# A four-layer graph network: layer 3's relu tile of six graphs transposed and in pairs, with new orders

### What does this kernel compute?

```python
def _layernorm(x, axis=-1, eps=1e-05):
    m = jnp.mean(x, axis=axis, keepdims=True)
    v = jnp.var(x, axis=axis, keepdims=True)
    return (x - m) / jnp.sqrt(v + eps)
...
        def hypergraph_conv(x, adj, W, b):
            N, C, _ = adj.shape
            H = (adj != 0).astype(x.dtype)
            w = adj.reshape(N, -1)[:, :C]
            xw = jnp.einsum('ncd,hd->nch', x, W)
            Dn = jnp.einsum('nce,ne->nc', H, w)
            Dn = jnp.where(Dn > 0, 1.0 / Dn, 0.0)
            Be = H.sum(axis=1)
            Be = jnp.where(Be > 0, 1.0 / Be, 0.0)
            m = Be[:, :, None] * jnp.einsum('nce,nch->neh', H, xw)
            out = Dn[:, :, None] * jnp.einsum('nce,neh->nch', H, m)
            return out + b
...
        h = jax.nn.relu(hypergraph_conv(x, adj, W1, b1))
        h = layer_norm(h, gamma, beta)
        y = hypergraph_conv(h, adj, W2, b2)
        return y + x
    x = _layernorm(x + _L0_gnn_ref(x, adj, adj, ...), axis=-1)
    x = _layernorm(x + _L1_gnn_ref(x, adj, ...), axis=-1)
    x = _layernorm(x + _L2_gnn_ref(x, adj, ...), axis=-1)
    x = _layernorm(x + _L3_gnn_ref(x, adj, ...), axis=-1)
```

### What does the change do?

For graphs 0 to 5, layer 3 goes by pairs. `mx` writes both graphs of a pair into one bank. The first product is turned round: W1 is the stationary operand and both graphs' columns move, so that the tile comes out with the 512 features on the partitions (in four chunks) and 256 nodes in the free dimension. The bank holds two chunks, so it is done in two halves. b1 becomes a bias of the relu, from a column that is loaded and transposed once. The tile needs no transpose before W2. The mean over the features comes from two more columns of `w2_s`, which hold 1/512; the mean square comes from a square on ScalarE, a sum of four chunks on VectorE and a small matmul per graph (`moments`), and three small operations on VectorE give the variance (`varh`). Graphs 6 and 7 keep the old form. The lists of all engines and the list of loads are new, and seven matmuls of ones (`keep_warm`) stand near the start of TensorE's list.

```diff
-        "qk@0 v_bias scores@0 v@0 qk@2 probsT0@0 probsT1@0 wa Dn0 scores@1 ctx@0 v@2 o@0 scores@2 gram probsT0@1 probsT1@1 bW sT@0",
...
-        "y2@3 h@2 y1@5 x2T@4 o@7 y3@0 sT@6 u@4 hW@1 v2@4 hT@2 x2T@5 ax@6 s2@4 mx@3 u@5 y3@1 y2@4 sT@7 y1@6 v2@5 h@3 s2@5 ax@7 hW@2",
...
+        "qk@0 keep_warm@0 scores@0 v_bias keep_warm@1 v@0 gram scores@1 bias2 probsT1@0 probsT0@0 qk@2 v@2 wa ctx@0 scores@2 Dn0 probsT0@1 probsT1@1 o@0",
...
+        "mx@0 v2@2 sT@4 o@5 s2@2 hA@0 y2@2 ctx@6 ax@4 probsT1@7 x2T@3 hB@0 y1@4 u@3 probsT0@7 sT@5 o@6 v2@3 hWA@0 s2@3 hWA@1 hWB@0",
+        "y2@3 ctx@7 ax@5 sT@6 x2T@4 hWB@1 moments@0 u@4 y1@5 v2@4 ax@6 mx@2 s2@4 o@7 y3@0 y1@6 y2@4 x2T@5 hA@2 y3@1 u@5 hB@2 v2@5 sT@7",
...
-    "x0T0 bias0 cols bias1 wqa wqb wk wv adj0 x0T1 rows w1l wo adjT wqk2 x0T3 x0_0 adj w2 x0T2 wv2 w1 x0_2",
+    "x0T0 wqa wqb wk bias0 bias1 cols wv adj0 wqk2 wo w1l x0T1 adj adjT x0T2 rows wv2 w1 x0_0 b1 x0T3 w2 x0_2",
...
+        PAIRED = GRAPHS - 2
+        hrel_pairs = (wqk_raw[:, :].rearrange("p m c f -> p (m c) f"), w2_raw[:, :])
+        hrel = w2_raw[:, :].rearrange("p (r c) f -> p r (c f)", r=2)
+        h_square = w1_raw[:, :].rearrange("p c (h k) -> p (c h) k", h=2)
+        square_sum = sb("square_sum", [128, 2 * N])
+        hs_flat = sb("hs", [128, 4 * KH * N], F32R)
+        hs = hs_flat[:, :].rearrange("p (r l c n) -> p r l c n", r=2, l=2, c=KH)
+        hs_pair = hs_flat[:, :].rearrange("p (l c n) -> p l c n", l=2, c=KH)
+        h_moments, mean_square, raw_var = (sb(n, [128, 2]) for n in ("h_moments", "mean_square", "raw_var"))
...
+            nc.gpsimd.memset(w2_s[:, 0, :, DIM:].bitcast(F32), 1.0 / HID)
+            nc.gpsimd.memset(w2_s[:, 1, :, DIM:].bitcast(F32), 0.0)
...
+            def rstdh(g):
+                if g >= PAIRED:
+                    return rstd_of("h", g)
+                r = g % 2
+                pool.wait_ge(signal("varh"), g + 1)
+                if g > 1:
+                    pool.wait_ge(signal("z3"), g - 1)
+                nc.gpsimd.tensor_tensor(rstd["h"][:, r:r + 1], vareps["h"][:, r:r + 1], minus_half[:, :], ALU.pow).then_inc(signal("rstdh"), 1)
...
+                pair, count = g // 2, 2 if g < PAIRED else 1
+                pe.wait_ge(signal("normed3"), g + count)
+                pe.wait_ge(signal("M"), QUADS if g == 0 else g // 4 + 1)
...
+                elif pair:
+                    pe.wait_ge(signal("relu"), 4 * pair)
+                    pe.wait_ge(signal("moments"), pair)
+                for j in range(count):
+                    for c in range(KD):
+                        at = DIM * j + 128 * c
+                        last = nc.tensor.matmul(b_mx(g)[:, at:at + 128], x3[:, (g + j) % 2, 128 * c:128 * c + 128], M[:, g + j, :], start=True, stop=True)
+                last.then_inc(signal("mx_written"), count)
+            def h_half(g, half):
+                pair = g // 2
+                pe.wait_ge(signal("mx_low"), g + 2)
+                pe.wait_ge(signal("w1_low"), 4)
+                if half:
+                    pe.wait_ge(signal("relu"), 4 * pair + 2)
+                for f in (2 * half, 2 * half + 1):
+                    last = split_terms(b_mx(g)[:, DIM * (f % 2):DIM * (f % 2) + DIM], lambda l, c: w1_s[:, l, c, 128 * f:128 * f + 128],
+                                       lambda r, c: mxs[:, 0:2, r, c, :], KD)
+                last.then_inc(signal("h_written"), 1)
+            def moments(g):
+                pair = g // 2
+                pe.wait_ge(signal("relu"), 4 * pair + 4)
+                pe.wait_ge(signal("square_sum"), pair + 1)
+                for j in range(2):
+                    last = nc.tensor.matmul(b_mx(g)[:, j:j + 1], square_sum[:, N * j:N * j + N], mean_col[:, :], start=True, stop=True)
+                last.then_inc(signal("moments_written"), 1)
+            def hW_half(g, half):
+                pair, own, dst = g // 2, slice(N * (g % 2), N * (g % 2) + N), ps[:, 2 + g % 2, 0:DIM + 2]
+                pe.wait_ge(signal("h_high"), 2 * pair + half + 1)
+                if half == 0:
+                    pe.wait_ge(signal("w2_low"), KH)
+                    pe.wait_ge(signal("masked1"), GRAPHS)
+                    if g > 1:
+                        pe.wait_ge(signal("res4"), g - 1)
+                for l, r in ((0, 0), (0, 1), (1, 0)):
+                    if l:
+                        pe.wait_ge(signal("h_low"), 2 * pair + half + 1)
+                    for c in (2 * half, 2 * half + 1):
+                        last = nc.tensor.matmul(dst, hs_pair[:, l, c, own], w2_s[:, r, c, :], start=(l == r == half == 0 and c == 0), stop=(l == 1 and c == KH - 1))
+                if half:
+                    last.then_inc(signal("z3_written"), 1)
...
+            def keep_warm(k):
+                for _ in range(KEEP_WARM[k]):
+                    nc.tensor.matmul(ps[:, 7, 0:N], ones_r[:, :].bitcast(F32), ones_r[:, :].bitcast(F32), start=True, stop=True)
...
+                pe.wait_ge(signal("loaded_b1"), 16)
+                nc.tensor.matmul(bank(6, DIM + 2), ones_r[:, :], bias_rows[:, BV2], start=True, stop=True)
+                nc.tensor.transpose(ps[:, 6, 2 * DIM - KH:2 * DIM], b1_rows[0:KH, :], ident[0:KH, 0:KH]).then_inc(signal("bank6_written"), 1)
...
+                if g < PAIRED:
+                    act.wait_ge(signal("mx_written"), g + 2)
+                    if g:
+                        act.wait_ge(signal("h_written"), g)
+                    nc.scalar.activation(mxs[:, :, 0], b_mx(g).rearrange("p (j c k) -> p j c k", j=2, c=KD), ACT.Copy).then_inc(signal("mx_high"), 2)
...
+            def relu_half(g, half):
+                pair = g // 2
+                act.wait_ge(signal("v2_bias"), 1)
+                if pair == 0:
+                    act.wait_ge(signal("qk_written"), 2)
+                    act.wait_ge(signal("wq_low"), 1)
...
+                act.wait_ge(signal("h_written"), 2 * pair + half + 1)
+                for f in (2 * half, 2 * half + 1):
+                    nc.scalar.activation(hrel_pairs[pair % 2][:, f], b_mx(g)[:, DIM * (f % 2):DIM * (f % 2) + DIM], ACT.Relu, bias=b1_col[:, f:f + 1]).then_inc(signal("relu"), 1)
...
+            def high_half(g, half):
+                pair, own = g // 2, slice(2 * half, 2 * half + 2)
+                act.wait_ge(signal("relu"), 4 * pair + 2 * half + 2)
+                if pair:
+                    act.wait_ge(signal("z3_written"), 2 * pair)
+                nc.scalar.activation(hs_pair[:, 0, own], hrel_pairs[pair % 2][:, own], ACT.Copy).then_inc(signal("h_high"), 1)
...
+            def square_half(g, half):
+                pair, own = g // 2, slice(2 * half, 2 * half + 2)
+                act.wait_ge(signal("relu"), 4 * pair + 2 * half + 2)
+                act.wait_ge(signal("w1_low"), 4)
+                if pair:
+                    act.wait_ge(signal("square_sum"), pair)
+                nc.scalar.activation(h_square[:, own], hrel_pairs[pair % 2][:, own], ACT.Square).then_inc(signal("h_square"), 1)
...
+                if g < PAIRED:
+                    dve.wait_ge(signal("mx_high"), g + 2)
+                    if g:
+                        dve.wait_ge(signal("h_written"), g)
+                    nc.vector.tensor_tensor(mxs[:, :, 1], b_mx(g).rearrange("p (j c k) -> p j c k", j=2, c=KD), mxs[:, :, 0].bitcast(F32), ALU.subtract).then_inc(signal("mx_low"), 2)
...
+            def low_half(g, half):
+                pair, own = g // 2, slice(2 * half, 2 * half + 2)
+                dve.wait_ge(signal("h_high"), 2 * pair + half + 1)
+                if pair:
+                    dve.wait_ge(signal("z3_written"), 2 * pair)
+                nc.vector.tensor_tensor(hs_pair[:, 1, own], hrel_pairs[pair % 2][:, own], hs_pair[:, 0, own].bitcast(F32), ALU.subtract).then_inc(signal("h_low"), 1)
+            def sqsum(g):
+                pair = g // 2
+                dve.wait_ge(signal("h_square"), 2 * pair + 2)
+                if pair:
+                    dve.wait_ge(signal("moments_written"), pair)
+                nc.vector.tensor_reduce(square_sum[:, :], h_square.rearrange("p f n -> p n f"), AX.X, ALU.add).then_inc(signal("square_sum"), 1)
+            def moments(g):
+                dve.wait_ge(signal("moments_written"), g // 2 + 1)
+                if g:
+                    dve.wait_ge(signal("varh"), g)
+                nc.vector.tensor_copy(h_moments[:, :], b_mx(g)[:, 0:2]).then_inc(signal("moments"), 1)
+            def varh(g):
+                r, mean = g % 2, ps[:, 2 + g % 2, DIM:DIM + 1]
+                dve.wait_ge(signal("moments"), g // 2 + 1)
+                dve.wait_ge(signal("z3_written"), g + 1)
+                nc.vector.tensor_scalar(mean_square[:, r:r + 1], mean, mean, None, ALU.mult).then_inc(signal("vector_step"), 1)
+                dve.wait_ge(signal("vector_step"), next_step("vector_step"))
```

(144 more changed lines are left out.)

1 line of the change is left out of this document (removed), and 71 rows, old and new, of the table ORDER.

### What did one profiled run look like?

One profiled execution on the slowest core, in us unless ns is written; L12 is line 12 of the kernel. 1 busy time (PEld: TensorE's weight loads), 2 busy tenths in 40 slices (PEclk: granted clock), 3 DMA queues, 4 the chain that ended last, 5 costly groups with the idle time before them and its releaser, 6 DMA issues.

```text
span 145.6 us, 3825 instructions; the slowest of 8 cores (142.2 to 145.6 us)
## 1 busy us (share of the span) xinstructions
PE 132.3 (91%) x1116; PEld 118.3 (81%) x1116; DVE 116.4 (80%) x484; ACT 89.3 (61%) x291; POOL 84.2 (58%) x150
## 2 busy tenths in 40 slices
PE   7984787999999999999999979999999999999850
PEld 7963776887998889979888949999989899888730
DVE  0534385886986998999999999999999899796881
ACT  4424977799999777878589737406374365435400
POOL 4303357699328626877679966047835585547542
PEclk9999999999999999999999999999999999999996
DMA  3898999910000000000000000000001001011112
GB/s 82 136 126 129 383 273 283 361 76 5 0 5 0 2 0 5 2 2 7 0 0 0 5 0 2 5 0 2 0 0 43 0 0 36 2 41 38 36 36 72
DMA packets 4328, 7.99 MB, mean 55 GB/s; under 512 B 594, under 2 KB 2258, under 8 KB 4308
## 3 DMA queue, kind: packets, MB, share of 16 engines
q1 hardware_dynamic: 4308, 7.75, 19.9%
HBM read 6.70 MB, written 1.05 MB: 53 GB/s over the span
## 4 chain that ended last, share of the span: by engine, by line
PE 49%; POOL 14%; issue 11%; DVE 11%; DMA 8%; SPq 3%; POOLq 1%; DVEq 0%
PE ps L407 22%; DMA w1l_raw<-w_l_dram 8%; DVE probs L1012 4%; PE ps L540 4%; POOL rstd L352 4%; POOL probs L339 3%; SPq L266 3%; PE ps L653 2%; PE ps L463 2%; PE ps L493 2%; PE ps L478 2%; POOL x3b L380 2%; DVE x L1001 2%; POOL vareps L348 2%; PE ps L556 2%
## 5 line engine op out<-in xcount | busy, mean ns | idle before, releaser
L803 ACT ACTIVATE probs<-probs,neg_max 128x128 f32<-128x128 f32 x64 | 24.8, 395 | 2.2 <-DVE neg_max L1017 2.1
L348 POOL TENSOR_TENSOR vareps<-mv,eps 128x1 f32<-128x1 f32 x32 | 7.0, 219 | 26.0 <-DVE mv L996 25.9
L339 POOL TENSOR_TENSOR probs<-probs,rsum 128x512 f32<-128x512 f32 x16 | 16.7, 1050 | 7.2 <-DVE rsum L1024 7.2
L1012 DVE CUSTOM_DVE_ANT_0 probs<-ps,adj_s 128x128 f32<-128x128 f32 x64 | 14.9, 286 | 6.5 <-PE ps L463 5.2
L352 POOL TENSOR_TENSOR rstd<-vareps,minus_half 128x1 f32<-128x1 f32 x32 | 18.6, 580 | 2.5
L990 DVE BATCH_NORM_STATS2 stats<-x 128x6 f32<-128x256 f32 x32 | 13.4, 419 | 0.2
L407 PE MATMUL ps<-w_s,hs 128*128 128x256 f32 x96 | 13.4, 290 | 0.0
L1001 DVE TENSOR_SCALAR x<-x,mv,rstd 128x256 f32<-128x256 f32 x26 | 11.5, 446 | 1.5 <-POOL rstd L352 1.4
L407 PE MATMUL ps<-w_s,mxs 128*128 128x512 f32 x48 | 12.5, 395 | 0.0
L803 ACT ACTIVATION_READ_ACCUMULATOR probs<-probs,neg_max 128x1 f32 x64 | 12.4, 193 | 0.0
L407 PEld LDWEIGHTS ps<-w_s,hs 128*128 128x128 f32 x96 | 12.0, 189 | 0.3
(11 more groups left out here) (157 smaller groups left out, 375.1 us busy)
## 6 DMA issues: line engine op xcount, KB each, us to landing
x0T<-xT_dram SPq DMA_DIRECT2D x4, 256.0 KB, 10.0
w_raw<-w_dram SPq DMA_DIRECT2D x2, 512.0 KB, 12.1
out_dram<-x SPq DMA_DIRECT2D x8, 128.0 KB, 1.9
x<-x_dram SPq DMA_DIRECT2D x1, 768.0 KB, 13.9
wvo_raw<-wvo_dram SPq DMA_DIRECT2D x2, 256.0 KB, 9.3
adjT_s<-adjT_dram SPq DMA_DIRECT2D x1, 512.0 KB, 9.6
wqk_raw<-wqk_dram SPq DMA_DIRECT2D x1, 512.0 KB, 8.8
vec_s<-vec_dram SPq DMA_DIRECT2D x1, 384.0 KB, 10.7
```

What stands on the lines that cost most here:

```text
L339: nc.gpsimd.tensor_tensor(probs[:, r, s], probs[:, r, s], rsum[:, r, s].to_broadcast([128, 4, N]), ALU.mult).then_inc(signal(f"probs{half} ...
L348: nc.gpsimd.tensor_tensor(vareps[n][:, r:r + 1], mv[n][:, r, 1:2], eps[:, :], ALU.add).then_inc(signal("gpsimd_step"), 1)
L803: last = nc.scalar.activation(probs[:, r, slot, :], probs[:, r, slot, :], ACT.Exp, bias=neg_max[:, r, slot:slot + 1], accum_out=row_sum[:, ...
L1012: last = nc.vector.tensor_tensor_reduce(probs[:, r, slot, :], ps[:, slot // 2, N * (slot % 2):N * (slot % 2) + N], adj_s[:, g], 1.0, LOWES ...
```

### How long did it take before?

| what | value |
|---|---|
| median of 3 runs | 148.56 us (148.28 to 150.88) |
| profiled execution, its own time | 147.39 us |
| its span, slowest core | 145.6 us (cores: 142.2 to 145.6) |
| TensorE busy | 132.3 us, 91% of the span |
| VectorE busy | 116.4 us, 80% |
| ScalarE busy | 89.3 us, 61% |
| GpSimd busy | 84.2 us, 58% |
| granted clock of TensorE, slowest core | 0.991 |

### Faster or slower?

New time over old: 1.026, so slower.

The changed kernel takes 151.60 us (median of 6 runs, 150.95 to 152.75) against 148.42 us for the kernel before beside it. The ratio is 1.026, with a 95% interval from 1.017 to 1.035: it is slower, and whether by more than 2% stays open. The profiled execution took 151.09 us; its eight spans go from 147.2 to 149.3 us, with a median of 148.35 us (before: 142.2 to 145.6, median 144.85).

The account below looks back on a forecast made before the run. The prediction took TensorE to bound layer 3's stretch, with VectorE just behind. From 148.6 us it took 4 for TensorE, added 1.5 for VectorE and took 1.5 for the start: 144.6 us, between 141.2 and 148.2 us.

Parts of the forecast that it names:

- TensorE bounds the stretch: Layer 3's stretch, 100 to 120 us: TensorE busy in all 20.00 us, VectorE just behind with 18.95 us.
- 4 us saved there: TensorE in layer 3's pairs: 1.9 us less per pair, nearly 6 us for three, counted as 4 us for overlap.
- VectorE gives back 1.5 us: VectorE in layer 3's pairs: half a microsecond to one more work per pair, costing about 1.5 us of the gain.
- a way to a slower kernel: Layer 3's pairs: VectorE's new work and waiting for both graphs delay z3 beyond TensorE's saving, about 149.5 us; no own chance.
- the start is worth 1.5 us: Between 10 and 20 us: new load order and early Gram product fill part of a hole, saving 1.5 us.
- The hole between 10 and 20 us: Early stretch with TensorE busy for only 7.02 us, a hole of 3 us, to be partly filled.
- the tail keeps its length: End of the kernel: the last two graphs stay as they were, so the tail's length does not change.

### Why was the prediction wrong?

**The main cause.** The changed kernel is 2.6% slower (ratio 1.026, interval 1.017 to 1.035) because it loses more in one late stretch than it gains ahead of it. From VectorE's residual of layer 2 for graph 3 to the one for graph 7 every core takes 36.8 to 36.9 us, where it took 30.0 us. These 6.8 us are more than the 3.6 us by which it is ahead at graph 3 (median of the eight cores). The largest part of the slowdown against the kernel before is the new variance of layer 3's norm. With it reduced to one small operation per graph on VectorE, which also takes out ScalarE's squares, the moments' matmuls and the waits for them, the ratio fell from 1.026 to 1.007 (1.000 to 1.013), the median span from 148.35 to 145.0 us, 0.15 us above the kernel before, and the late stretch to 34.3 us. The largest single item in it is that VectorE's sum of squares reads chunks 1,024 bytes apart: with the same sum over neighbours it took 1.21 instead of 1.96 us, and the late stretch was 1.8 us shorter. But the variance is not all that the forecast missed. With no variance at all the late stretch still took 34.0 to 34.1 us, 4.0 us more than before, though VectorE was busy there for less (26.8 against 27.3 us). By exclusion these 4.0 us belong to the pairs and the new lists, which the forecast put at nothing in its sum; which of the two was not isolated.

**That TensorE bounds the stretch and that 4 us saved there come off the time: this step failed.** The saving was smaller than forecast. Bias matmuls and transposes fell from 8.6 to 2.2 us of busy time, but the second product rose from 13.4 to 14.5 us, and the small matmuls of the moments, which the forecast left out, took 1.7 us; in all TensorE's groups of layer 3 fell by 3.0 us. In the late stretch TensorE's busy time even rose, from 30.0 to 34.9 us, as the new lists put more work into it. And the time did not hang on the saving: with 24 transposes put back, 3.6 us busy, the changed kernel took 151.43 us and 36.9 us for the late stretch, no more than without. That TensorE was busy for 20.00 of 20 us in the kernel before was thus no sign that a saving there would show after the change: VectorE stood at 18.95 us beside it, and VectorE's work was raised. Whether TensorE held the kernel before was not tested by itself.

**That VectorE gives back 1.5 us: right in kind, too small.** The forecast took the sum at 1.21 us, from a reduction of 1,024 neighbours; spaced, it took 1.96 us. It also did not count that the low halves now have both inputs in SBUF: six of them took 5.3 us, where six of the old ones at 0.68 us would take 4.1 us. By its rows VectorE's work for the pairs rose by 1.7 us a pair, where half a microsecond to one was forecast, and leaving the variance out took 2.6 us off the late stretch. The forecast had named a way to a slower kernel, about 149.5 us, by VectorE's new work and by the wait for both graphs of a pair. VectorE's new work did cost time, but 4.0 us of the loss in the late stretch stayed without it; the wait for both graphs was not tested by itself.

**That the start is worth 1.5 us: right in sign, but not by the way forecast.** At graph 0's residual of layer 2 the changed kernel is 2.4 us ahead by the medians of the cores. The hole between 10 and 20 us, which was to be filled, took mostly matmuls of ones: 1.9 of the 2.4 us by which TensorE's busy time rose there. With layer 3 in its old form under the new loads, ones and lists, 2.7 us are gained at that point, so the lead is not the form's. It was lost later.

**That the tail keeps its length: right.** From graph 7's residual of layer 2 to the end of the span it takes 18.5 us before and 18.6 us after, and between 18.2 and 18.7 us in the slowest core of every kernel that was profiled, with the variance in or out, with the old form or the new. So what the pairs save in layer 3 counts only if graph 7 gets there sooner; by the medians of the cores it got there 3.3 us later.

**What stays open.** Half of VectorE's relief was not paid out: copying one chunk in place of the sum took 4.5 us off VectorE and 2.0 us off the late stretch, hardly more than the 1.8 us that the sum over neighbours brought with 2.2 us off VectorE. And the 4.0 us that stay in the late stretch with no variance at all were not traced to their places. TensorE is busy there for 32.85 of 34.04 us, against 30.03 of 30.03 us before, and VectorE waits in turn for GpSimd, TensorE and ScalarE. So either TensorE's longer work there or the waits between the engines can be the cause; transposes put back into that kernel would tell, and were not tried. The new lists with the old form were no answer: they took 154.97 us, and 39.5 us for the late stretch.

### What carries over to other kernels?

When two engines stand at 95% or more in the same stretch, a change that moves work from one to the other is priced on the one that receives it, and a busy share of 100% on the giver promises nothing by itself: put the saved work back as idle instructions and see whether the time moves. Look for the event after which the rest has a fixed length (here graph 7's residual of layer 2 and 18.5 us) and price only what reaches it. Compare the time between two such events on all cores: here it agreed within 0.1 us, where the ratios of whole runs were uncertain by 0.5 to 1.6%. When new orders come with a new form, give the orders a price of their own. Take the price of an operation from a row with the same spacing and the same memories, not only the same size.

### What did the runs show of the hardware?

A reduction on VectorE of 1,024 float32 elements per partition to 256 took 1.96 us when the four that are added lie 1,024 bytes apart, and 1.21 us when they are neighbours; the rest of the kernel was the same. The Trainium skill's page "SBUF — State Buffer", in the section on the DMA port swizzle, says that SBUF has lines of 16 bytes and that each access that crosses to a new line pays a penalty. The pair of runs agrees with it, as four neighbours fill one such line and the spaced ones lie in four; that the lines are the reason was not shown.

Of the six VectorE subtractions of 512 elements with both inputs in SBUF (the low halves), four took 0.66 to 0.69 us. The other two, of 1.57 and 0.96 us, began 0.02 and 0.32 us after GpSimd had started an operation on SBUF. These are lines of the timelines of the kernel after, GpSimd's two first:

```profile
84.10 1.04 POOL L353 TENSOR_TENSOR probs<-probs,rsum 128x512 f32<-128x512 f32 x1
```

```profile
123.65 0.74 POOL L306 TENSOR_TENSOR x2s<-wvo_raw,x2s 128x256 fp32r<-128x256 f32 x1 [0.98 <-ACT x2s L916]
```

```profile
84.12 1.57 DVE L1286 TENSOR_TENSOR hs<-wqk_raw,hs 128x512 fp32r<-128x512 f32 x1 [0.17 <-ACT hs L967]
...
123.97 0.96 DVE L1286 TENSOR_TENSOR hs<-wqk_raw,hs 128x512 fp32r<-128x512 f32 x1
```

GpSimd's operations ended at 85.14 and 124.39 us, and VectorE's 0.55 and 0.54 us later, so VectorE seems to have stood still meanwhile. The old subtraction, with one input in PSUM, took 0.67 to 0.69 us all eight times. The Trainium skill's page "SBUF — State Buffer", in the section on the two separate sides of SBUF, says that a VectorE operation with two SBUF inputs and a GpSimd operation that reads SBUF take a shared pair of ports in turn, and that the one that comes second blocks; the trace agrees in both pairs of lines.
